# A GCN and mixture-of-experts kernel: self loops as a diagonal product and class sums left to TensorE, with the next block's first one-hots made before the values

**Trace summary.** The page is one execution under the profiler, slowest core; times in us unless marked ns, Lnnn a source line. Parts: engine busy times, 40 slices in busy tenths (PEclk is TensorE's granted clock), DMA queues, the critical chain, the costliest instruction groups (busy, mean ns, idle before and its releaser), DMA issues.

```text
span 2708.7 us, 65114 instructions
## 1 busy us (share of the span) xinstructions
PE 2459.9 (91%) x20499; PEld 2058.8 (76%) x20500; DVE 1644.1 (61%) x3440; ACT 875.3 (32%) x1921; POOL 263.7 (10%) x210
## 2 busy tenths in 40 slices
PE   2883999999999999999999999949999999999998
PEld 2883878787787878778898898837777777777776
DVE  8999899999999999972333333443333333333333
ACT  1555555555555555451111111112222222222221
POOL 0000000000000000000022102221112112112112
PEclk9996999999999999999999999969999999999999
DMA  4000222222222222226677777751221212222211
GB/s 129 0 0 8 86 92 87 92 87 91 85 92 87 90 86 92 87 93 185 201 231 231 218 213 231 232 177 28 31 31 32 33 31 33 32 31 33 32 31 24
DMA packets 188127, 251.15 MB, mean 93 GB/s; under 512 B 25236, under 2 KB 184195, under 8 KB 187575
## 3 DMA queue, kind: packets, MB, share of 16 engines
q1 hardware_dynamic: 160096, 216.84, 25.5%
q0 software_dynamic: 20352, 26.26, 5.7%
q10 hardware_dynamic: 7596, 6.94, 0.7%
HBM read 131.14 MB, written 119.46 MB: 93 GB/s over the span
## 4 chain that ended last, share of the span: by engine, by line
PE 66%; DVE 17%; issue 12%; DVEq 2%; DMA 1%; ACT 1%; SPq 0%; ACTq 0%; POOLq 0%
PE ps L1180 25%; PE ps L1360 18%; PE ps L1377 11%; PE ps L1150 3%; DVE hid L1607 3%; PE ps L1369 3%; DVE late L1651 2%; DVE late L1613 2%; DVE late L1638 2%; PE ps L1162 2%; PE ps L1197 2%; DVE w L1520 1%; DVE late L1619 1%; DVE w L1521 1%; PE ps L1350 1%
## 5 line engine op out<-in xcount | busy, mean ns | idle before, releaser
L1180 PE MATMUL ps<-w 128*128 128x256 f16 x4802 | 592.0, 276 | 13.6 <-issue 13.6
L1180 PE MATMUL ps<-acc,w 128*128 128x256 f16 x4802 | 541.9, 273 | 6.0 <-DMA w<-cells 6.0
L1180 PEld LDWEIGHTS ps<-acc,w 128*128 128x128 f16 x4802 | 470.4, 99 | 60.1 <-issue 6.7
L1180 PEld LDWEIGHTS ps<-w 128*128 128x128 f16 x4802 | 457.9, 99 | 72.5 <-issue 13.9
L1360 PE MATMUL ps<-w,tiles 128*128 x1696 | 507.9, 452 | 2.9 <-DVE hid L2047 2.2
L1360 PEld LDWEIGHTS ps<-w,tiles 128*128 128x128 f32 x1696 | 322.1, 190 | 156.3 <-issue 5.6
L912 ACT CAST w<-ps 128x896 f16<-128x896 f32 x343 | 310.0, 904 | 308.9 <-PE ps L1162 291.6
L1651 DVE TENSOR_TENSOR late<-late,w 128x1792 bf16<-128x1792 bf16 (+1 forms) x392 | 377.5, 984 | 6.8 <-PE ps L1162 3.7
L2047 DVE TENSOR_TENSOR hid<-hid,ps 128x684 f32<-128x684 f32 x106 | 91.9, 867 | 320.8 <-PE ps L1369 294.4
L754 POOL DMA_INDIRECT expert_lists<-late,pos_i x98 | 98.0, 1000 | 1708.0 <-DVE pos_i L1989 1680.2
L1162 PE MATMUL ps<-late 128*128 128x128 bf16 x2401 | 198.0, 221 | 54.6 <-DVE late L1651 47.9
(11 more groups left out here) (251 smaller groups left out, 2711.3 us busy)
## 6 DMA issues: line engine op xcount, KB each, us to landing
cells<-w SPq DMA_DIRECT2D x343, 224.0 KB, 1.9
w<-cells SPq DMA_DIRECT2D x343, 224.0 KB, 3.2
tiles<-expert_lists SPq DMA_DIRECT2D x106, 130.0 KB, 2.1
w<-rest_rows SPq DMA_DIRECT2D x49, 128.0 KB, 3.1
acc<-in_x SPq DMA_DIRECT2D x1, 6144.0 KB
late<-in_x SPq DMA_DIRECT2D x48, 128.0 KB, 2.4
out_rows<-late ACTq DMA_DIRECT2D x48, 128.0 KB, 3.3
w<-in_w SPq DMA_DIRECT2D x23, 237.0 KB, 2.9
```

Source lines behind the costliest of these rows:

```text
L1180: mm = nc.tensor.matmul(psSum[dr], cells[q][:, c], of[:, part, q * CELLS + c], start=q == 0 and c == 0 and part == 0, stop=q == BATCHES - ...
```

**Old kernel.**

| what | before |
|---|---|
| median of 3 runs | 2706.68 us (2706.05 to 2706.98) |
| the profiled execution | 2710.48 us, span 2708.7 us |
| busy over the span: PE, PEld, DVE, ACT | 91%, 76%, 61%, 32% |
| the first convolution's steady stretch, 600 to 700 us: PE, DVE, ACT busy | 91.59, 92.17, 50.73 us of 100 |
| granted clock there, as a share of the full one | 0.98 |
| chain of waits, 700 to 745 us: the four L1197 products (f32, width 256) | 0.87 us |

**Task.**

```python
def _gcn_norm(edge_index, num_nodes):
    ...
    deg = jax.ops.segment_sum(ew, dst, num_segments=num_nodes)
    dis = jnp.where(deg > 0, jax.lax.rsqrt(deg), 0.0)
    norm = dis[src] * ew * dis[dst]
def conv(z, W, b):
    h = z @ W
    msg = h[src] * norm[:, None]
    return jax.ops.segment_sum(msg, dst, num_segments=n) + b
z = jax.nn.relu(conv(x, W1, b1))
z = conv(z, W2, b2)
nrm = jnp.maximum(jnp.linalg.norm(z, axis=-1, keepdims=True), 1e-12)
x = x + z / nrm
# then: x + sum of the two chosen experts' gated outputs of layernorm(x)
```

**Change tried.** The product of the self loops becomes a matmul into the sum: ScalarE makes a diagonal matrix from the scaled loop counts, and TensorE multiplies it with the block's rows. `take_sums` is gone from VectorE, and ScalarE scales straight from PSUM. The class sums over three groups are no longer added by VectorE; `prefix` runs each of its products for all three. On VectorE `cell_hots(d + 1, ..., 0, ...)` now stands before `values(d + 2, ...)`.

```diff
+        loop_diag = tiles2[:, near_cols:near_cols + 2 * P].rearrange("p (r n) -> p r n", r=2)
...
                 nc.scalar.activation(scaled_loops[:, one], loops[:, one], ACT.Identity, bias=row_scale[:, one], scale=row_scale[:, one]).then_inc(loops_scaled, 1)
+                gate(act, loops_scaled, 2 * b + 1)
+                if not first:
+                    gate(act, cells_used, BATCHES * b)
+                nc.scalar.activation(loop_diag[:, par], ident[:], ACT.Copy, scale=scaled_loops[:, one]).then_inc(loops_scaled, 1)
...
-            def scale_agg(b):
-                gate(act, sums_taken, b + 3)
+            def scale_agg(b, r):
+                gate(act, cells_used, BATCHES * b + 2 * BATCHES)
                 gate(act, agg_turned, b + 1)
-                nc.scalar.activation(z_now, acc_block(b), ACT.Copy, scale=dis_unscaled[:, bass.ds(b, 1)]).then_inc(agg_scaled, 1)
+                nc.scalar.activation(z_now, psSum[r], ACT.Copy, scale=dis_unscaled[:, bass.ds(b, 1)]).then_inc(agg_scaled, 1)
...
             def prefix(b, first=False):
-                pe.wait_ge(classes_made, HALF * b + HALF)
+                pe.wait_ge(classes_made, b + 1)
...
-                nc.tensor.matmul(psPrefix..., less_upper[:], class_marks[:, 0, :, 0:NB]..., start=True, ...)
+                for m in range(HALF):
+                    nc.tensor.matmul(psPrefix..., less_upper[:], class_marks[:, m, :, 0:NB]..., start=m == 0, ...)
                 for c in reversed(range(CLASSES - 1)):
-                    nc.tensor.matmul(psPrefix[:, c + 1:], less_ones[:], class_marks[:, 0, c // 2, 0:NB, c % 2]...)
+                    for m in range(HALF):
+                        nc.tensor.matmul(psPrefix[:, c + 1:], less_ones[:], class_marks[:, m, c // 2, 0:NB, c % 2]...)
...
             def aggregate(q, n, d, dr, layer=0):
...
-                    pe.wait_ge(sums_taken, d + (NB * layer + 1))
                     if layer == 0:
                         pe.wait_ge(parts2_made, d + 1)
+                    else:
+                        pe.wait_ge(sums_taken, d + (NB + 1))
                 of = (parts, parts2)[layer]
+                if layer == 0 and q == BATCHES - 1:
+                    pe.wait_ge(loops_scaled, 2 * d + 2)
+                    nc.tensor.matmul(psSum[dr], loop_diag[:, dr], acc_block(d), start=False, stop=False, skip_group_check=True)
...
-            def classes_on(b, m):
-                gate(dve, classes_made, HALF * b + m)
-                v.tensor_tensor(class_marks[:, 0], class_marks[:, 0], class_marks[:, m], ALU.add).then_inc(classes_made, 1)
...
-            def take_sums(d, dr):
-                gate(dve, cells_used, BATCHES * d + 2 * BATCHES)
-                gate(dve, loops_scaled, d + 1)
-                v.scalar_tensor_tensor(acc_block(d), acc_block(d), scaled_loops[:, bass.ds(d, 1)], psSum[dr], ALU.mult, ALU.add).then_inc(sums_taken, 1)
...
                 cell_hots(d, dr, 1, 1)
-                if not first:
-                    take_sums(d - 1, 1 - dr)
                 if slots_of_next:
                     slot_hots(d + 1, 0)
                     slot_hots(d + 1, 1)
                 if bucket:
                     classes(d + 2)
                     apart(d + 2)
-                    classes_on(d + 2, 1)
                 cell_hots(d, dr, 2, 0)
-                if bucket:
-                    classes_on(d + 2, 2)
                 cell_hots(d, dr, 2, 1)
                 if slots_of_next:
                     slot_hots(d + 1, 2)
                 cell_hots(d, dr, 3, 0)
                 cell_hots(d, dr, 3, 1)
+                if not last:
+                    cell_hots(d + 1, 1 - dr, 0, 0)
+                    cell_hots(d + 1, 1 - dr, 0, 1)
                 if bucket:
                     values(d + 2, 0)
                     values(d + 2, 1)
-                if not last:
-                    cell_hots(d + 1, 1 - dr, 0, 0)
-                    cell_hots(d + 1, 1 - dr, 0, 1)
                 if not first:
                     low2(d - 1, 1 - dr)
```

More of the change, by code:

```diff
@@ L290, in build @@
         near = tiles2[:, 0:near_cols].bitcast(BF16).rearrange("p (c s t) -> p c s t", c=CG, t=2)
-        assert near_cols <= 1200
+        loop_diag = tiles2[:, near_cols:near_cols + 2 * P].rearrange("p (r n) -> p r n", r=2)
+        assert near_cols + 2 * P <= 1200
         z_now = tiles2[:, 1200:1200 + D]
@@ L948, in block_cells @@
                     if q == 0 and not first:
-                        scale_agg(d - 1)
+                        scale_agg(d - 1, 1 - dr)
                     if q == 1 and slots_of_next:
@@ L968, in _ @@
             block_cells(NB - 1, 0, (NB - 3) // 2, bucket=False, slots_of_next=False, last=True)
-            scale_agg(NB - 1)
+            scale_agg(NB - 1, 0)
             cut_agg(NB - 1, 0)
@@ L1129, in prefix @@
             def prefix(b, first=False):
-                pe.wait_ge(classes_made, HALF * b + HALF)
+                pe.wait_ge(classes_made, b + 1)
                 if not first:
                     pe.wait_ge(prefix_kept, b)
-                nc.tensor.matmul(psPrefix.rearrange("p (c t) s -> p c t s", t=2), less_upper[:],
-                                 class_marks[:, 0, :, 0:NB].rearrange("p c s t -> p c t s"), start=True, stop=True, skip_group_check=True)
+                for m in range(HALF):
+                    nc.tensor.matmul(psPrefix.rearrange("p (c t) s -> p c t s", t=2), less_upper[:],
+                                     class_marks[:, m, :, 0:NB].rearrange("p c s t -> p c t s"), start=m == 0, stop=True, skip_group_check=True)
                 for c in reversed(range(CLASSES - 1)):
-                    nc.tensor.matmul(psPrefix[:, c + 1:], less_ones[:],
-                                     class_marks[:, 0, c // 2, 0:NB, c % 2].unsqueeze(1).to_broadcast([P, CLASSES - 1 - c, NB]),
-                                     start=False, stop=True, skip_group_check=True)
+                    for m in range(HALF):
+                        nc.tensor.matmul(psPrefix[:, c + 1:], less_ones[:],
+                                         class_marks[:, m, c // 2, 0:NB, c % 2].unsqueeze(1).to_broadcast([P, CLASSES - 1 - c, NB]),
+                                         start=False, stop=True, skip_group_check=True)
                 nc.tensor.matmul(psPrefix, ones_b[0:1, :], cap_row[:, 0:NB].unsqueeze(1).to_broadcast([1, CLASSES, NB]),
@@ L1429, in _ @@
             dve.sem_inc(first_added, 2)
-            dve.sem_inc(sums_taken, 2)
+            dve.sem_inc(sums_taken, 2 + NB)
             dve.sem_inc(parts2_made, 2)
@@ L1724, in _ @@
             apart(0)
-            for m in range(1, HALF):
-                classes_on(0, m)
             values(0, 0, first=True)
@@ L1741, in _ @@
             apart(1)
-            for m in range(1, HALF):
-                classes_on(1, m)
             dve.wait_ge(squares_summed, 2 + NBLK)
@@ L1779, in _ @@
             v.tensor_copy(left_i[:], psLeft).then_inc(left_known, 1)
-            take_sums(NB - 1, 0)
             low2(NB - 1, 0)
```

**Predicted.** It took a loop between VectorE and TensorE to bound the first convolution. 2707 + 19 - 8 - 2 = 2716 us, 2714 with a little more clock given back; likeliest 2714, range 2695 to 2731 us.

**After the run.** Change in run time: +0.67%.

| | before | after |
|---|---|---|
| median | 2706.83 us (2706.05 to 2710.88) | 2725.82 us (2725.22 to 2726.77) |
| profiled execution | 2710.48 us | 2725.22 us |
| span of it | 2708.7 us | 2723.4 us |
| last VectorE instruction of the first convolution (`low2` of block 49) starts | 1221.66 us | 1234.80 us |

The kernel became slower: ratio 1.0067, 95% interval 1.005 to 1.0085. Of the 14.7 us between the two spans, 13.1 had been lost when the first convolution ended. Its prologue even got shorter: the `hit` of the third block starts at 255.85 us instead of 259.24. So the loop over the blocks itself lost 16.5 us (978.95 us from there to the end against 962.42), and everything behind it the other 1.6 us.

A forecast was written before the change was run, and what follows sets the result against it.

The forecast's parts named there:

- the main term: First convolution's block loop: ScalarE's slot copy delays the VectorE chain by 0.78 us a block, about 37 us.
- the copy of the slots enters the loop: Next block's cell one-hots read ScalarE's slot copy, so VectorE's chain starts near 705.3, not 704.52: 0.78 us later every block.
- leaving out `take_sums` frees four tenths a block: VectorE's shift in the first convolution, 715.34 to 715.73, leaves the loop: some 19 us saved over 48 blocks.
- moving the class sums neither costs nor gives anything here: VectorE's `classes_on` only lengthen its 0.94 us idle; TensorE's twelve added products, about 1.0 us, fit its stretched wait.
- What the shorter waits give back of the clock: Lower-clock aggregates behind TensorE's waits (3.17 us against 1.7) cost 15 us in all; half returns, -8 us.
- +19, -8 and -2 us: Block loop net 0.39 us a block slower, +19; lower-clock aggregates rarer, -8; prologue and last block, -2.
- The strongest way to the other side: All slow stretches vanish, ScalarE hands over slots only 0.4 us late, loop breaks even: 2692 us; faster given 0.27.

**Why the prediction was right, and where its terms were off.**

The prediction was slower, likeliest 2714 us in 2695 to 2731; measured were 2725.82 us. It came out slower by the mechanism that the prediction named, but at a higher price: the main term was some 10 us too small, and smaller misses made up part of it.

**The main cause: the order on VectorE alone makes the kernel slower, by more than the whole change does.** VectorE and TensorE drive each other. TensorE finishes the slots of the next block, VectorE does about 10.9 us of work up to the cell one-hots that TensorE waits for, then the slot one-hots, from which TensorE needs about 7 us to the next slots. In the old order the first step of VectorE's part, `values`, only has to wait until TensorE no longer reads its buffer; ScalarE copies the slots meanwhile. In the new order the first step is `cell_hots`, which reads that copy, so the copy lies in the loop: VectorE goes on 1.14 us after TensorE and not 0.15, which is 0.99 us more in every block. With this order alone changed in the kernel before, it took 2752.0 us against 2708.2, its median beside these runs. With the old order put back in the changed kernel it took 2679.3 us against 2725.8, and the block shrank from 19.86 to 18.87 us, the same 0.99 us.

**That the copy of the slots enters the loop: right, its size too small.** The prediction had 0.78 us a block, the end of the copy plus 0.13 us of hand-over, a guess that no row showed. Measured were 0.99 us: in the changed kernel the copy ends at 710.31 and VectorE starts at 710.65, 0.34 us later. The 0.21 us of difference are 10 us over the blocks, the largest miss in the sum. The trace of the kernel before held a closer figure, in the last block, where no `values` stands ahead of `cell_hots`:

```profile
1191.81 0.75 PE L1150 MATMUL ps<-hid,late 128*128 128x100 bf16 x12
...
1193.18 0.18 ACT L877 COPY late<-ps 128x1 f32<-128x1 f32 x1
...
1193.62 2.09 DVE L1651 TENSOR_TENSOR late<-late,w 128x1792 bf16<-128x1792 bf16 x2 [3.07 <-ACT late L877]
```

There the copy ends at 1193.36 and VectorE goes on 0.26 us later, 1.06 us behind TensorE; less the 0.15 us, that would have been 0.91 us a block.

Letting ScalarE make that copy before the copy of the cells brought the lag to 0.90 us, the block to 19.63 us and the kernel to 2713.2 us, so the loop follows this lag almost one to one.

**That leaving out `take_sums` frees four tenths a block: right.** Between the kernel with only the order changed and the one with order and self loops changed (class sums still on VectorE), which differ only in the self loops, a block went from 20.25 to 19.86 us, 0.39 us, and the time from 2752.0 to 2729.9 us. The 22 us also hold six blocks at the lower clock, 1.6 us each, which the second kernel no longer had.

**That moving the class sums neither costs nor gives anything here: right.** With them back on VectorE the block stayed at 19.86 us, VectorE's idle time before `cell_hots` going from 2.42 to 1.93 us and TensorE's wait before `build` from 0.54 to 1.26 us. With them and the diagonal on TensorE its work grew by 1.47 us a block (a block 0.60 us longer, with 0.82 us of waits instead of 1.69), where the prediction had 1.4, and it did fit into the waits. The whole kernel took 4 us more with the sums put back; these lie in the experts' stage and their cause is open.

**What the shorter waits give back of the clock: right in kind, both figures off.** The prediction put the aggregates at the lower clock at 15 us and took half of them back, 8 us. In the kernel before 7 of 45 blocks had one and took 20.91 us instead of 19.26, 11.5 us in all, and in the changed kernel all of them are gone (granted clock 1.00 from 300 to 1100 us, 0.99 before). That this comes of the shorter waits was not shown by itself: with the class sums back on VectorE, TensorE waited 1.26 us before `build`, longer than in the kernel before, and 0.28 us before `to_slots`, and the slow stretches were gone as well.

**The sum.** A block grows by 0.99 - 0.39 = 0.60 us at the full clock, 28 us over 47 blocks. Less the 11.5 us of slow stretches 17 us remain; the trace has 16.5 from the third block's `hit` to the end of the first convolution. The prologue gave 3.4 us, where the prediction had 2 us for it and the last block together, and 1.6 us were lost behind the first convolution: 14.7 us between the two profiled spans. Between the medians there are 19.0 us; the profiled execution of the kernel before was itself 4 us above its median, and what sets its executions apart was not looked into. Against the prediction's +19, -8 and -2 us, these are 9 us more for the loop, 3.5 us more given back by the clock, 1.4 us more by the prologue, and 1.6 us of loss that it did not have.

**The strongest way to the other side, that all slow stretches vanish and ScalarE hands over only 0.4 us late: half of it happened.** The slow stretches did vanish, but the lag grew by 0.99 us.

**What was not seen: how much the rest of the change was worth.** The prediction weighed both halves as one sum. Without the new order the moves to TensorE take the block to 18.87 us and the kernel 29 us below the one before, with TensorE busy for 199.92 of 200 us: 0.39 us a block come from `take_sums`, and the slow stretches are gone here too (clock 1.00). What each move gives by itself in the old order was not tried. (The Trainium skill, "Perfetto Trace Analysis", section "Identifying the Most-Contended Engine", says that matmul busy time is no good measure of how near TensorE is to its limit, and to use the work done as a share of the peak and the busy share of the weight loads instead. Here both busy times rise from the kernel before to the slower changed one, 731 to 766 us and 640 to 670 us of 800, and both rise further in the fastest one, to 199.92 and 177.56 of 200: part of the rise is added products, so neither tells the direction of the time. The wait that closes the loop does.)

**What to carry to other kernels.**

Where two engines wait for each other in turn, first look which instruction opens each engine's part: one that only needs the other engine's result to be finished can hide a third engine's copy of it, while one that reads the copy puts the copy and two hand-overs into every round. Cost such a step by what it makes the waiting engine start later, with hand-overs read from the same pair of engines elsewhere in the trace; 0.2 us in 47 rounds was the largest error here. And work moved to the busiest engine costs nothing as long as that engine's waits for the loop are longer than the work.

**What the runs showed of the hardware.**

A hand-over from ScalarE to VectorE took 0.33 to 0.34 us here from the end of the copy to the start of the next instruction (710.31 to 710.65 in the changed kernel, 704.01 to 704.34 in the one with only the order changed), and 0.26 us in the last block of the kernel before (1193.36 to 1193.62), where the one from TensorE to VectorE took 0.15 us by the modelled ends of the matmuls (704.37 to 704.52, 705.38 to 705.53).

In the kernel before TensorE fell to its 1.2 GHz level (0.51 over 3.20 us) behind waits of 1.01 and 0.68 us. Every block has these waits, but only 7 of the 45 steady ones read 0.92 and took 20.91 us. With only the order changed the waits were 1.32 and 0.68 us in the block shown, and 6 of 45 blocks read 0.92. The clock read 1.00 over the steady stretch of the kernel with the class sums back on VectorE, which waits 1.26 and 0.28 us in each block, and of the changed kernel with 0.54 and 0.28 us. What distinguishes these was not tried.
